# Graph attention on eight cores: the order of roots, adjacency conversion and join evictions

## What was changed

In the first pass the root of a pair of tiles stands behind the high part of the next tile in ScalarE's queue, no longer ahead of the normalisation. The roots of tiles 1 and 2 and the statistics of tiles 1 and 2 stand earlier. The loads of the adjacency are spread over fewer items, GpSimd converts all of it before its first maximum, and its ones for `seq_y` come after that maximum. The last two tiles' `take_b0` are taken singly. At a join VectorE takes the maximum, then y and b of the tile being projected, then the differences. The W_out splits stand at slightly other items.

```diff
@@ -112,16 +112,16 @@
 
 
 
-SPREAD = {0: (2, 3), 1: (4,), 2: (5, 6), 3: (7,), 4: (8, 9)} | {q: (q + 5,) for q in range(5, T - 5)}
+SPREAD = {0: (3,), 1: (4,), 2: (5, 6), 3: (7,), 4: (8, 9)} | {q: (q + 5,) for q in range(5, T - 5)}
 SCALES = [(t,) for t in range(5)] + [tuple(range(t, min(t + 2, T))) for t in range(5, T, 2)]
 SCALE_OF = {t: i for i, group in enumerate(SCALES) for t in group}
 
 AT_ONCE = 7
 SPREAD_IN = {t: q for q, tiles in SPREAD.items() for t in tiles}
 ROOTS, SCALED_LATER = {}, {}
-for i in range(2, len(SCALES)):
+for i in range(3, len(SCALES)):
     q = SPREAD_IN[SCALES[i][-1]]
-    ROOTS.setdefault((q, "behind") if i < AT_ONCE else (q + 1, "ahead"), []).append(i)
+    ROOTS.setdefault(q if i < AT_ONCE else q + 1, []).append(i)
     if i >= AT_ONCE:
         SCALED_LATER[q + 1] = i
 
@@ -174,15 +174,20 @@
 ITEMS, AT, COMPARED, MASKED, MADE = plan()
 TAIL = Q
 
-ADJ_AT = tuple(2 + 29 * n // 15 for n in range(ADJ_CHUNKS))
+ADJ_AT = tuple(1 + 25 * n // 15 for n in range(ADJ_CHUNKS))
 
 W_AT = {9 + 2 * k: (1, k) for k in range(K)}
 W_AT |= {T + 10 + 2 * k: (2, k) for k in range(K)}
 W_AT |= {2 * T + 4 + 2 * k: (3, k) for k in range(K)}
-W_AT |= {3 * T + n: (4, k) for k, n in enumerate((2, 4, 11, 13, 19, 21, 26, 28))}
+W_AT |= {3 * T + n: (4, k) for k, n in enumerate((6, 8, 11, 14, 19, 22, 26, 29))}
 WA_AT = {n + 2: c for n, (c, k) in W_AT.items() if k == K - 1 and c < NP}
 
 WO_HEADS = (CH[0] - 1, H0[2], H0[2] + 1, H0[2] + 2)
+
+
+
+B0 = [(t, t + 1) for t in range(0, T - 2, 2)] + [(T - 2,), (T - 1,)]
+B0_OF = {t: i for i, group in enumerate(B0) for t in group}
 
 
 def head_ended(u):
@@ -512,14 +517,12 @@
                     pool.wait_ge(top_made, c + 1)
                     pool.partition_all_reduce(top_all[:, hs], top[:, hs], P, RMAX).then_inc(top_all_made, 1)
 
-                for n in range(ADJ_CHUNKS - 1):
+                for n in range(ADJ_CHUNKS):
                     make_adj(n)
-                    if n == ADJ_CHUNKS - 3:
-
-                        pool.wait_ge(xn_made, T)
-                        pool.memset(seq_y[:, :, :, DH:DC], 1.0).then_inc(ones_made, 1)
                 top_of_all(0)
-                make_adj(ADJ_CHUNKS - 1)
+
+                pool.wait_ge(xn_made, T)
+                pool.memset(seq_y[:, :, :, DH:DC], 1.0).then_inc(ones_made, 1)
                 for c in range(1, NP):
                     top_of_all(c)
 
@@ -737,7 +740,7 @@
                         act.wait_ge(arow_loaded[h % AROW_SLOTS], 16 * (h // AROW_SLOTS + 1))
                     c, t = CHUNK[h], BLK * b + j
                     if c == 0:
-                        act.wait_ge(b0_taken, t // 2 + 1)
+                        act.wait_ge(b0_taken, B0_OF[t] + 1)
                     else:
                         act.wait_ge(b_taken, (c - 1) * T + place(c, t) + 1)
                     i = act.activation(m1[:, u % M1_SLOTS, j, :].bitcast(I8), arow[:, h % AROW_SLOTS, :], ACT.Sign,
@@ -788,7 +791,8 @@
                     take_hi(0, n)
                 for k in range(3, K):
                     split_hi(0, k)
-                root(1)
+                    if k == 5:
+                        root(1)
                 norm(1)
                 before = None
                 for n, (q, u) in enumerate(ITEMS):
@@ -804,17 +808,15 @@
                             take_low(h, 0)
                             take_low(h, 1)
                     if q is not None and q < T:
-                        for i in ROOTS.get((q, "ahead"), ()):
-                            root(i)
-                        if 0 < q and q + 2 < T:
+                        if q == 0:
+                            root(2)
+                        if q + 2 < T:
                             norm(q + 2)
                         if q + 1 < T:
                             for p in range(2):
                                 take_hi(q + 1, p)
-                        for i in ROOTS.get((q, "behind"), ()):
+                        for i in ROOTS.get(q, ()):
                             root(i)
-                            if q == 0 and i == 2:
-                                norm(2)
                         if q == T - 2:
 
                             act.activation(scale[:, 0:1], scale[:, 0:1], ACT.Exp, scale=0.0)
@@ -944,15 +946,14 @@
                                       ).then_inc(y_taken, 1)
 
                 def take_b0(i):
-
-                    ts = slice(2 * i, 2 * i + 2)
-                    dve.wait_ge(y0_taken, 2 * i + 2)
+                    n, ts = len(B0[i]), slice(B0[i][0], B0[i][-1] + 1)
+                    dve.wait_ge(y0_taken, B0[i][-1] + 1)
                     if i:
                         dve.wait_ge(b0_taken, i)
-                    dve.tensor_tensor(b_prod, seq_x[:, :, ts, 0:DH],
-                                      a12[:, 1:2, :].unsqueeze(2).to_broadcast([P, CH[0], 2, DH]), ALU.mult).then_inc(b_prod_made, 1)
+                    dve.tensor_tensor(b_prod[:, :, 0:n], seq_x[:, :, ts, 0:DH],
+                                      a12[:, 1:2, :].unsqueeze(2).to_broadcast([P, CH[0], n, DH]), ALU.mult).then_inc(b_prod_made, 1)
                     dve.wait_ge(b_prod_made, i + 1)
-                    dve.tensor_reduce(bs[:, 0:CH[0], ts], b_prod, AX_X, ALU.add).then_inc(b0_taken, 1)
+                    dve.tensor_reduce(bs[:, 0:CH[0], ts], b_prod[:, :, 0:n], AX_X, ALU.add).then_inc(b0_taken, 1)
 
                 def take_a(c, t):
                     if c:
@@ -971,10 +972,13 @@
                     hs = slice(H0[c], H0[c] + CH[c])
                     if c == 0:
                         dve.wait_ge(warmed, 1)
-                        dve.wait_ge(b0_taken, T // 2)
+                        dve.wait_ge(b0_taken, len(B0))
                     else:
                         dve.wait_ge(b_taken, c * T)
                     dve.tensor_reduce(top[:, hs], bs[:, hs], AX_X, ALU.max).then_inc(top_made, 1)
+
+                def differences(c):
+                    hs = slice(H0[c], H0[c] + CH[c])
                     dve.wait_ge(top_all_made, c + 1)
                     if c:
                         dve.wait_ge(ex_made, 2 * c)
@@ -1091,9 +1095,11 @@
                     split_lo(0, k)
                 for n in range(2):
                     take_lo(0, n)
-                for k in range(3, K):
+                for k in range(3, 5):
                     split_lo(0, k)
                 spread(1)
+                for k in range(5, K):
+                    split_lo(0, k)
                 before = ended = None
                 for n, (q, u) in enumerate(ITEMS):
                     if before is not None:
@@ -1102,9 +1108,13 @@
                             finish(before // 2)
                         before = None
                     if n == T:
-                        take_b0(T // 2 - 1)
+                        take_b0(len(B0) - 1)
                     if n and n % T == 0:
                         tops(n // T - 1)
+                        if q is not None:
+                            take_y(q)
+                            take_b(q)
+                        differences(n // T - 1)
                     elif n > T and n % T == 2:
                         factors(n // T - 1)
                     for v in MASKED[n]:
@@ -1119,6 +1129,8 @@
                         finish(ended // 2)
                     ended = None
                     if q is not None and q < T:
+                        if q == 0:
+                            spread(2)
                         if q + 1 < T:
                             for p in range(2):
                                 take_lo(q + 1, p)
@@ -1132,8 +1144,10 @@
                             dve.wait_ge(a12_made, 1)
                         if q and q % 2 == 0:
                             take_b0(q // 2 - 1)
+                        if q == T - 1:
+                            take_b0(len(B0) - 2)
                     if q is not None:
-                        if q >= T:
+                        if q >= T and n % T:
                             take_y(q)
                             take_b(q)
 
```

## The program it belongs to

```python
h = relu((x - mean(x)) / sqrt(var(x) + 1e-5))            # x: 4096 x 1024
seq = (h @ W_seq).reshape(N, H, DH)                      # N 4096, H 16 heads, DH 64
score1 = einsum('nhd,d->hn', seq, a1)
score2 = einsum('nhd,d->hn', seq, a2)
scores = leaky_relu(score1[:, :, None] + score2[:, None, :], 0.2)
scores = scores + (1.0 - adj)[None] * -65500.0           # adj: 4096 x 4096
attn = softmax(scores, axis=-1)
hidden = einsum('hij,jhd->ihd', attn, seq).reshape(N, 1024)
out = x + elu(hidden @ W_out + b_out)
```

## Baseline

| what | value |
|---|---|
| median of 3 runs | 731.49 us (731.43 to 732.08) |
| profiled execution, its own time | 731.16 us |
| span of its slowest core | 729.0 us (cores 726.0 to 729.0) |
| TensorE matmul busy | 675.5 us, 93% |
| TensorE weight load busy | 585.6 us, 80% |
| VectorE busy | 544.0 us, 75% |
| ScalarE busy | 520.4 us, 71% |
| GpSimd busy | 47.4 us, 7% |
| TensorE idle before the first matmul of a tile in pass 0 | 13.8 us |

### One profiled run, no edit

How to read it: one execution, slowest core, us unless ns; L and a number is a source line. 1 busy time by engine, 2 the same in 40 slices (tenths; PEclk the granted TensorE clock), 3 DMA queues, 4 the chain that set the end, 5 groups by cost and what they waited for, 6 DMA issues and landing times. The chain is left out here.

```text
span 729.0 us, 18685 instructions; the slowest of 8 cores (726.0 to 729.0 us)
## 1 busy us (share of the span) xinstructions
PE 675.5 (93%) x7684; PEld 585.6 (80%) x7684; DVE 544.0 (75%) x1089; ACT 520.4 (71%) x908; POOL 47.4 (7%) x30
## 2 busy tenths in 40 slices
PE   4788878789899999999999999999899999998997
PEld 2566656567799999999999999999899999688753
DVE  5598778877697797883789776637898695788825
ACT  4445656659698788884696877637989886599714
POOL 0032331233100000000000000000000000000000
PEclk9899999999999999999999999999999999999999
DMA  8876687866433333332434334524465465000002
GB/s 254 284 257 227 226 311 263 198 245 199 133 128 131 109 105 116 103 124 81 131 97 134 117 106 132 170 78 131 146 217 175 133 203 189 17 2 2 1 2 115
DMA packets 29641, 105.56 MB, mean 145 GB/s; under 512 B 3301, under 2 KB 3301, under 8 KB 29302
## 3 DMA queue, kind: packets, MB, share of 16 engines
q1 hardware_dynamic: 29558, 104.38, 44.3%
HBM read 85.46 MB, written 18.91 MB: 143 GB/s over the span
## 5 line engine op out<-in xcount | busy, mean ns | idle before, releaser
L743 ACT ACTIVATE m<-arow,bs 128x512 int8<-128x512 f32 x512 | 321.6, 710 | 17.6 <-PE acc L614 9.9
L614 PE MATMUL acc<-vals,m 128*128 128x130 f16 x4096 | 250.7, 220 | 3.7 <-DVE vals L1031 3.6
L614 PEld LDWEIGHTS acc<-vals,m 128*128 128x128 fp8e4 x4096 | 244.5, 97 | 6.4 <-DVE vals L1031 4.4
L539 PE MATMUL yb<-wy,hT 128*128 128x260 f16 (+1 forms) x512 | 134.9, 263 | 5.9 <-DVE bs L934 5.8
L541 PE MATMUL yb<-wy,hT 128*128 128x260 f16 (+1 forms) x512 | 134.5, 263 | 0.0
L540 PE MATMUL yb<-wy,hT 128*128 128x260 f16 (+1 forms) x512 | 134.3, 262 | 0.0
L539 PE MATMUL yb<-wx,hT 128*128 128x260 f16 (+1 forms) x416 | 119.8, 288 | 13.8 <-DVE hT L899 13.7
L540 PE MATMUL yb<-wx,hT 128*128 128x260 f16 (+1 forms) x416 | 119.6, 288 | 0.0
L541 PE MATMUL yb<-wx,hT 128*128 128x260 f16 (+1 forms) x416 | 119.4, 287 | 0.0
L762 ACT ACTIVATE vals<-prod 128x520 f16<-128x520 f32 x128 | 75.4, 640 | 43.0 <-PE acc L614 21.8
L1031 DVE SCALAR_TENSOR_TENSOR vals<-vals,prod 128x520 f16<-128x520 f16 x128 | 84.3, 700 | 17.1 <-ACT vals L762 17.1
(11 more groups left out here) (143 smaller groups left out, 750.8 us busy)
## 6 DMA issues: line engine op xcount, KB each, us to landing
hT<-hT_by_tile SPq DMA_DIRECT2D x87, 512.0 KB, 3.9
seq_y<-x SPq DMA_DIRECT2D x32, 512.0 KB, 6.7
hT_by_tile<-hT SPq DMA_DIRECT2D x20, 512.0 KB, 3.8
hidT<-adj SPq DMA_DIRECT2D x16, 512.0 KB, 7.3
arow<-a_by_head SPq DMA_DIRECT2D x16, 256.0 KB, 4.5
wst<-w_out SPq DMA_DIRECT2D x8, 512.0 KB, 4.5
hT_by_tile<-prod SPq DMA_DIRECT2D x6, 512.0 KB, 3.8
hT_by_tile<-hid SPq DMA_DIRECT2D x6, 512.0 KB, 3.5
```

Of the source, the lines that this page charges most:

```text
L539: pe.matmul(y, left[:, 0, k, :], hi[:, k, c0:c1], start=k == 0, stop=False)
L614: i = pe.matmul(acc[:, it, m * 2 * DC:(m + 1) * 2 * DC], mask[:, j, it * P:(it + 1) * P], vals[:, u % V_SLOTS, j, m].rearrange("p x d -> p ...
L743: i = act.activation(m1[:, u % M1_SLOTS, j, :].bitcast(I8), arow[:, h % AROW_SLOTS, :], ACT.Sign, bias=bs[:, h, b * BLK + j:b * BLK + j + 1])
```

## Timing with the edit

New time over old: 0.9875, so faster.

| | before | after |
|---|---|---|
| median time | 731.46 us (730.64 to 732.08, 4 runs) | 722.46 us (721.26 to 722.90, 4 runs) |
| ratio | 1 | 0.9875, 95% interval 0.9858 to 0.9892 |
| profiled span of the slowest core | 729.0 us (core 6) | 720.9 us (core 1) |
| spans of all cores | 726.0 to 729.0 us | 714.8 to 720.9 us |
| TensorE matmul busy | 675.5 us | 672.7 us |

The kernel is 9.0 us faster. The forecast was 711 us, a gain of 20.5 us: the time lies inside the range of 704 to 723 us, but more than half of the forecast gain is missing. A gain of 1.2% also counts as "same" where 2% are asked for "faster", and "same" had a chance of 0.04.

The account below looks back on a forecast made before the run. The prediction took the first pass to be bound by a loop through three engines, not TensorE's own work. From 731.5 us it subtracted 15.5 (loop), 4 (joins) and 1 (first tiles), giving 711 us, range 704 to 723 us.

Parts of the forecast that it names:

- first pass: Table term for the first pass: 15 to 16 us from about 13 pairs of tiles, plus 1 us from tile 1's earlier product.
- The loop: First pass: a loop through three engines binds; ScalarE idles about 3.5 us every second tile for the variance, VectorE 1.88 us.
- The new pace: First pass: about 9.2 us per pair of tiles instead of 10.52, VectorE the limit; 1.2 us for each of about 13 pairs.
- The join order: At the joins: evicting y and b while GpSimd reduces the maximum removes most of 2.7 + 3.1 us of waits, counted as 4.
- What is won early lasts to the end: Later passes: they keep TensorE 98% busy, so time won early lasts to the end.
- The earlier roots and statistics of tiles 1 and 2: First three tiles: tile 1's product comes 3 us earlier, of which VectorE's queue gives back all but 1 us.

## Review

### Why the prediction was wrong

The main cause of the measured outcome is the root's place in ScalarE's queue. On the kernel before, that one change gave 713.85 us against 731.59 us, a gain of 17.7 us. The whole change gave 9.0 us, because its other parts cost 8.6 us; with the root put back ahead of the normalisation they left 737.12 us against 731.32 us.

Two steps of the prediction failed: that the new order at the joins wins 4 us, and that the later passes hand on what is won early, with nothing priced for the W_out splits that the change moves there. On the slowest core, whose span fell by 8.1 us, the sum came out like this:

| term | forecast gain, us | measured gain, us |
|---|---|---|
| first pass | 16.5 | 13.8 |
| joins | 4 | 0.1 |
| moved W_out splits in the last pass | 0 | -4.7 |
| behind the last b | 0 | -1.1 |
| sum | 20.5 | 8.1 |

- **The loop.** That the first pass is bound by a loop in which ScalarE waits about 3.5 us for the variance before it normalises and takes the high part was right. With the root behind the high part, a pair of tiles that nothing else holds up takes 8.5 to 8.6 us in place of 10.52 us.
- **The new pace.** The forecast was 9.2 us per pair with VectorE as the limit, and a loss to DMA that was named but left out of the sum. The changed kernel showed 9.2 us in the mean of its cores, but for another reason, so that is luck: with the root moved alone the mean was 8.6 to 8.9 us per core, with TensorE busy 48.0 of 50 us on the slowest core and VectorE 46.75, and the rest are loads of x that came late. The DMA share rose from 0.82 to 1.00 in 100 to 150 us on the slowest core, and VectorE waited for x for 2.5 to 7.8 us per core. The sum also took 1.2 us for each of about 13 pairs, where 10.52 - 9.2 is 1.3 us and the change moves twelve roots; these two nearly cancel. The first pass gained 13.8 us on the slowest core and 15 to 20 us on the others.
- **The join order, forecast to win 4 us of waits of 2.7 and 3.1 us on b.** It costs about 2.3 us. With the old order put back in the changed kernel, the passes behind the joins were 2.3 us shorter in total and the time the same within its interval (721.44 against 722.46 us). The wait of 2.7 us at the first join came from GpSimd, whose reduction started at 186.64 us though its input was ready at 184.5 us. Behind that wait TensorE's granted clock fell to 0.50 for some 3 us. With all conversions done before the maximum the reduction starts 0.14 us behind it, the wait is 0.7 us or less under either order at the join, and the clock stays up; this gave 2.4 us in the second pass on the slowest core. The 3.1 us were misread: only 0.59 us of them stood near the third join, and 2.46 us stood 22.5 us behind it; with the new order and the splits of W_out at their old items that wait was still 2.47 us. The new order raised the 0.59 to 1.68 us. Its cost is seen at the second join: VectorE evicted the new tile before the differences, stood idle 1.84 us until its projection was done, and the differences came 2.7 us after the last b in place of 1.0 us. ScalarE's powers and VectorE's products wait for these differences.
- **"What is won early lasts to the end."** For the root alone this held: the first maximum came 17.8 us earlier in the mean of the cores and the time was 17.7 us less. For the whole change it failed, because the step looked at TensorE's busy share in the later passes and not at what the change itself puts into the queues there. It moves five of the eight W_out splits in the last pass. VectorE needs 1.21 us and ScalarE 1.04 us for one, and two of them came to stand in VectorE's queue right behind the finishing of two heads. TensorE's waits on b in the last pass rose from 3.05 to 8.7 us, 4.6 us of it by the splits and 1.1 us by the join order. With the splits alone put back the kernel took 717.63 us, 4.8 us less.
- **The adjacency part**, which was not priced in the first pass either. On top of the root alone it cost 2.8 us (716.68 against 713.85 us). Longer waits for x account for 2.3 of the 4.0 us by which the first maximum came later.
- **The earlier roots and statistics of tiles 1 and 2**, forecast to bring tile 1 forward by 3 us and to keep 1 us of it. They were not run by themselves, but traces show them. ScalarE's eviction of tile 1 starts at 29.0 us in the mean of the cores, against 30.5 us in the kernel with the root and the adjacency part alone. At the last tile the lead is still 1.5 to 2.3 us in three kernels with this first pass. Another 0.7 us comes between the last eviction and the maximum (1.5 against 2.3 us), where the last two tiles' `take_b0` are taken singly. So this part is worth 2 to 3 us at the first maximum (167.2 to 168.0 against 170.2 us), and the whole change needs it to come near the 166.2 us of the root alone.

Of the 8.6 us that the other parts cost, 4.8 belong to the splits, 1.0 in the time and 2.3 in the passes to the join order, 2.8 to the adjacency part, and 1.1 to the last store, which lands later in the changed kernel and the four made from it by an edit, and in none of the other three; why stays open. Against them stand the 2 to 3 us of the earlier statistics. These figures come from different kernels and add up only roughly.

### What to carry to other kernels

In a pipeline over several in-order queues, look for the short instruction that waits for another engine ahead of long work that doesn't need it: the 0.20 us root held back 2.3 us of ScalarE's work in every second tile, and moving it alone gave 17.7 us. Price every moved instruction of a change in the stage where it lands, also where TensorE is 98% busy: five splits of 1.2 us on VectorE, moved by one to four items, cost 4.8 us. See where a wait stands before a change is credited with it: 2.46 of 3.1 us "at the joins" stood 22.5 us behind one. And when a loop gets faster, ask first what it loads per tile: here the pace ran into a full DMA, and the adjacency loads brought forward then cost 2.8 us.

### What the runs showed of the hardware

Between an elementwise conversion on GpSimd and the reduction over the partitions that follows it there lie 5.8 to 7.9 us of idle time that no wait explains, even where the reduction's input was there long before. With the adjacency loads spread out again in the changed kernel, the reduction started at 177.98 us, though the last conversion had ended at 170.42 and the maximum was made by 168.74 us. The way back takes 6.9 to 8.6 us. The kernel before shows both:

```profile
176.18 2.77 POOL L506 TENSOR_SCALAR adjT<-hidT 128x1024 uint8<-128x1024 f32 x1 [3.47 <-DMA hidT<-adj]
186.64 0.39 POOL L513 PARTITION_ALL_REDUCE top_all<-top  x1 [7.69 <-issue]
195.43 2.81 POOL L506 TENSOR_SCALAR adjT<-hidT 128x1024 uint8<-128x1024 f32 x1 [8.39 <-issue]
```

In the changed kernel the last conversion ends at 155.3 us, and the reduction starts 0.14 us after the maximum of 170.33 us is made. What GpSimd does in that time was not tried and stays open.

The other is how the cores part once DMA is full. In the kernel before, the first maximum came within 0.8 us on all cores; in the changed kernel it came between 164.1 and 170.3 us, in the order of how long VectorE waited for x only roughly (3.6 us on the earliest core, 7.8 us on the latest). On the latest core one wait of 4.37 us for x left TensorE idle for 3.09 us, up to 148.11 us, and its granted clock then fell to 0.50, which is 1.2 of 2.4 GHz (us, busy time of PE, PEld, DVE, ACT and POOL, granted clock, DMA share, GB/s):

```profile
146.00:148.00 2.00, 0.00 (x0) 0.00 (x0) 1.93 (x7) 1.14 (x3) 0.00 (x0) 0.95 0.98 385
148.00:150.00 2.00, 1.89 (x8) 1.09 (x9) 1.90 (x8) 1.65 (x3) 1.17 (x1) 0.50 0.91 371
150.00:152.00 2.00, 2.00 (x12) 1.27 (x11) 1.97 (x3) 1.26 (x4) 1.60 (x1) 0.70 0.45 184
152.00:154.00 2.00, 2.00 (x18) 1.71 (x17) 1.55 (x4) 0.92 (x2) 1.46 (x1) 1.00 0.29 119
```

The matmuls of `multiply` started 0.27 us apart there, and 0.14 us apart at 143 us. In 100 to 200 us no other core of this kernel shows such a fall, and with the root alone none does. So part of the spread comes from late loads and part from the clock behind them; how much each takes was not tried. The time is that of the slowest core, so such a spread costs some 3 us against the mean.
